# Attention and feed-forward block: output projections of the first two tiles made in parts among the units of attention

### Which function is being tuned?

```python
def attention(query, ctx, mask):             # 16 heads of 32
    q, k, v = query @ Wq + bq, ctx @ Wk + bk, ctx @ Wv + bv      # split into heads
    scores = where(mask == 0, -inf, q @ k.T * 32 ** -0.5)
    return softmax(scores) @ v @ Wo + bo

def bitlinear(x, w):                         # w ternary by its mean |w|, x int8 by its row's max |x|
    return einsum("bsi,oi->bso", act_quant(x), weight_quant(w))

x = x + attention(layernorm(x), ctx, mask)   # x: 16 x 224 x 512, ctx: 16 x 750 x 512
n = layernorm(x)
x = x + bitlinear(silu(bitlinear(n, w_gate)) * bitlinear(n, w_up), w_down)   # inner 2048
```

### What does the change do?

The projection of tiles 0 and 1 is cut into its four quarters (two matmul passes each in the records), which are issued behind units 1 to 5 by a table. The two sums now stand open side by side, so tile 1 gets bank 6; the turning of x, which uses bank 6, waits for the residual of tile 1. The total of the down weights moves to bank 5 and is made behind unit 6; VectorE makes the mean of it behind unit 7. Tiles 2 and 3 are projected as before.

```diff
     def total_of(self, m):
-        return self.c["bank"][6][:, 480 + CHUNKS * m:480 + CHUNKS * (m + 1)]
+        return self.c["bank"][5 if m == 2 else 6][:, 480 + CHUNKS * m:480 + CHUNKS * (m + 1)]
...
-        self.pT, self.pX, self.pG, self.pU, self.pD = bank[6], bank[7], bank[0:2], bank[2:4], bank[5]
+        self.pT, self.pX, self.pG, self.pU, self.pD = bank[6], (bank[7], bank[6], bank[7], bank[7]), bank[0:2], bank[2:4], bank[5]
...
     def project(self, pe, t):
+        for k in range(KC):
+            self.project_part(pe, t, k)
+
+    def project_part(self, pe, t, k):
+
         pe.wait_ge(self.c["wo_loaded"], 16)
         if self.att:
-            pe.wait_ge(self.att["o_taken"], QUADS if t < 2 else UNITS)
-        at_least(pe, self.x1_ready, t)
-        for k in range(KC):
-            ins = self.nc.tensor.matmul(self.pX[0:QT, :], self.c["oT"][:, k, t * QT:(t + 1) * QT], self.c["wo"][:, k, :],
-                                        start=(k == 0), stop=(k == KC - 1))
-        ins.then_inc(self.a_ready, 1)
+            pe.wait_ge(self.att["o_taken"], k + 1 if t < 2 else UNITS)
+            if t < 2:
+                pe.wait_ge(self.att["v_taken"], 2 * B)
+                pe.wait_ge(self.tern.mean_chain, 4)
+        if t >= 2:
+            pe.wait_ge(self.x1_ready, 1 if t == 2 else 3)
+        ins = self.nc.tensor.matmul(self.pX[t][0:QT, :], self.c["oT"][:, k, t * QT:(t + 1) * QT], self.c["wo"][:, k, :],
+                                    start=(k == 0), stop=(k == KC - 1), skip_group_check=True)
+        if k == KC - 1:
+            ins.then_inc(self.a_ready, 1)
 
     def turn_x(self, pe, t):
         pe.wait_ge(self.xq_ready, t + 1)
         at_least(pe, self.xq_placed, t)
-        pe.wait_ge(self.tern.mean_chain, 5)
+        pe.wait_ge(self.x1_ready, 2)
...
     def pe_early(self, pe, n):
-        if n == 4:
-            self.project(pe, 0)
-        if n == 5:
-            self.project(pe, 1)
-            self.tern.total(pe, 2)
+        for t, k in PROJECT_AFTER.get(n, ()):
+            self.project_part(pe, t, k)
         if n == 6:
             self.turn_x(pe, 0)
+            pe.wait_ge(self.att["o_taken"], 6)
+            self.tern.total(pe, 2)
...
         if n == 5:
             self.scaled(dve, 0)
             self.quantised(dve, 0)
-            self.tern.mean(dve, 2)
             self.residual(dve, 1)
         if n == 6:
             self.moments(dve, 1)
             self.scaled(dve, 1)
+        if n == 7:
+            self.tern.mean(dve, 2)
...
+PROJECT_AFTER = {1: ((0, 0),), 2: ((0, 1), (1, 0)), 3: ((0, 2),), 4: ((0, 3), (1, 1)), 5: ((1, 2), (1, 3))}
```

More of the change, by code:

```diff
@@ L343, in residual @@
         dve.wait_ge(self.x_biased, t + 1)
-        self.nc.vector.tensor_tensor(self.x1[t], self.pX[0:QT, :], self.x1[t], ALU.add).then_inc(self.x1_ready, 1)
+        self.nc.vector.tensor_tensor(self.x1[t], self.pX[t][0:QT, :], self.x1[t], ALU.add).then_inc(self.x1_ready, 1)
     def moments(self, dve, t):
@@ L953, in fast_phase @@
     p.window(sem)
-    ffn.att = {"o_taken": p.o_taken, "p_ready": p.p_ready}
+    ffn.att = {"o_taken": p.o_taken, "p_ready": p.p_ready, "v_taken": p.v_taken}
     with nc.Block() as block:
```

### What did one profiled run look like?

The page is one execution under the profiler, slowest core; times in us unless marked ns, Lnnn a source line. Parts: engine busy times, 40 slices in busy tenths (PEclk is TensorE's granted clock), DMA queues, the critical chain, the costliest instruction groups (busy, mean ns, idle before and its releaser), DMA issues.

```text
span 156.6 us, 2759 instructions; the slowest of 8 cores (154.4 to 156.8 us)
## 1 busy us (share of the span) xinstructions
PE 132.2 (84%) x1086; PEld 82.4 (53%) x1086; DVE 113.7 (73%) x211; ACT 89.2 (57%) x98; POOL 10.1 (6%) x20
## 2 busy tenths in 40 slices
PE   0659999898888999878999969997989889995840
PEld 0325768775565565445445534644555545663840
DVE  0068499846878889999979788499889895787120
ACT  6000678759589656999542752679933843844100
POOL 4002000008400000000010010010001000000000
PEclk9999999999999999999999999999999999999598
DMA  4999799999999958600000000000000020010220
GB/s 132 173 324 342 222 320 351 333 324 370 299 318 335 347 167 262 234 0 4 0 0 4 0 0 0 0 4 0 0 0 2 0 60 3 0 59 0 63 58 17
DMA packets 4053, 20.08 MB, mean 128 GB/s; under 512 B 601, under 2 KB 833, under 8 KB 2114
## 3 DMA queue, kind: packets, MB, share of 16 engines
q1 hardware_dynamic: 3906, 19.73, 39.5%
q10 hardware_dynamic: 128, 0.11, 0.3%
HBM read 18.92 MB, written 0.92 MB: 127 GB/s over the span
## 4 chain that ended last, share of the span: by engine, by line
PE 41%; DVE 25%; ACT 13%; issue 11%; DMA 6%; SPq 1%; DVEq 0%; ACTq 0%
DVE mx_kept L718 8%; PE banks L257 8%; PE banks L235 7%; DMA shared_kept<-in_kc 6%; ACT turning_kept L800 4%; PE banks L830 3%; PE banks L302 3%; PE banks L895 3%; PE banks L871 3%; DVE raw_kept L380 3%; ACT raw_kept L316 3%; PE banks L913 2%; PE banks L289 2%; ACT shared_kept L100 2%; PE banks L917 2%
## 5 line engine op out<-in xcount | busy, mean ns | idle before, releaser
L800 ACT ACTIVATE turning_kept<-banks,mcol_kept 96x896 f32<-96x896 f32 x16 | 15.2, 1003 | 10.4 <-PE banks L898 9.4
L718 DVE TENSOR_REDUCE mx_kept<-banks 112x8 f32<-112x1536 f32 x8 | 14.1, 1758 | 6.2 <-PE banks L871 6.2
L830 PE MATMUL banks<-shared_kept 128*128 128x384 f32 x32 | 12.8, 556 | 6.7 <-DMA shared_kept<-in_kc 6.7
L257 PE MATMUL banks<-gate_bf_kept,shared_kept 128*112 128x512 bf16 x64 | 16.6, 381 | 1.4 <-DVE raw_kept L380 1.4
L316 ACT ACTIVATE raw_kept<-banks,m_gu 112x512 f32<-112x512 f32 x16 | 11.0, 686 | 9.9 <-PE banks L257 9.8
L257 PE MATMUL banks<-up_bf_kept,shared_kept 128*112 128x512 bf16 x64 | 16.4, 379 | 0.0
L235 PE MATMUL banks<-wo_kept,wv_or_o_kept 128*112 128x512 f32 x32 | 14.7, 601 | 1.4 <-issue 1.4
L337 ACT ACTIVATE raw_kept<-raw_kept,m_hs 112x1024 int16<-112x1024 f32 x7 | 8.0, 1146 | 11.7 <-DVE m_hs L399 11.7
L380 DVE TENSOR_TENSOR raw_kept<-raw_kept,banks 112x512 f32<-112x512 f32 x16 | 10.9, 682 | 4.6 <-ACT raw_kept L316 4.6
L742 DVE RECIPROCAL rs_kept<-banks 128x224 f32<-128x224 f32 x8 | 12.4, 1550 | 1.6 <-PE banks L917 1.6
L830 PEld LDWEIGHTS banks<-shared_kept 128*128 128x128 f32 x32 | 6.8, 220 | 11.6 <-DMA shared_kept<-in_kc 7.3
(11 more groups left out here) (122 smaller groups left out, 242.9 us busy)
## 6 DMA issues: line engine op xcount, KB each, us to landing
raw_kept<-in_gate SPq DMA_DIRECT2D x4, 1024.0 KB, 19.4
raw_kept<-in_up SPq DMA_DIRECT2D x4, 1024.0 KB, 11.3
raw_kept<-in_down SPq DMA_DIRECT2D x4, 1024.0 KB, 7.2
shared_kept<-in_kc SPq DMA_DIRECT2D x4, 448.0 KB, 7.7
shared_kept<-in_wq SPq DMA_DIRECT2D x1, 1024.0 KB, 11.1
wv_or_o_kept<-in_wv SPq DMA_DIRECT2D x1, 1024.0 KB, 12.9
wo_kept<-in_wo SPq DMA_DIRECT2D x1, 1024.0 KB, 26.2
x_kept<-in_x SPq DMA_DIRECT2D x2, 448.0 KB, 7.7
```

Of the source, the lines that this page charges most:

```text
L257: ins = self.nc.tensor.matmul(pout[n % 2][0:QT, :], self.xqT[t % 2][:, k, :], w[:, k, n * 512:(n + 1) * 512], start=(k == 0), stop=(k == K ...
L718: self.nc.vector.tensor_reduce(out, self.pS.rearrange("q j (a k) -> q j a k", a=2), AX.X, ALU.max, negate=True).then_inc(self.max_done, 1)
L800: self.nc.scalar.activation(self.c["p"][n % 2][:, half], self.pE[:, :, half * SQ:(half + 1) * SQ], ACT.Exp, scale=SCALE, bias=self.c["mcol ...
L830: ins = self.nc.tensor.matmul(self.pK[m][:, 0:KEYS], self.c["wk"][:, k, m * P:(m + 1) * P], self.c["ctxT"][:, k, :], start=(k == 0), stop= ...
```

### What were the times without the change?

| | |
|---|---|
| median of 3 runs | 158.87 us (157.5 to 160.14) |
| the profiled execution's own time | 158.52 us |
| its span on the slowest core (core 4) | 156.8 us |
| spans of the eight cores | 154.4 to 156.8 us |
| granted TensorE clock, by core | 0.977 to 0.998 of full speed |
| busy share in the span: PE, DVE, ACT | 84%, 73%, 57% |
| chain that ended last, share by engine | PE 41%, DVE 25%, ACT 13%, issue 11%, DMA 6% |
| projection matmuls (L235), all 32 | 14.7 us busy, 601 ns each |

### What happened to the run time?

Run time went down by 0.67%.

The kernel after the change takes 157.24 us (median of 20 runs, 156.38 to 160.56), the kernel before beside it on the same chips 158.58 us. The ratio is 0.9933, with a 95% interval of 0.9914 to 0.9952, so the change brings 1.06 us (0.76 to 1.36): faster, by much less than 2%. The medians are of all runs and the ratio is of the fast ones alone, so 1.06 us is not the difference of the two medians, 1.34 us. The profiled execution has a span of 155.7 us on its slowest core (core 0), and the eight cores take 153.6 to 155.7 us.

What follows compares the result with a forecast made beforehand. TensorE, waiting for ScalarE and held by whole projections, then VectorE's chain from unit 5 to the third projection set the pace; 0.46 + 0.68, or 1.1 us, less 0.2 gives 0.9 net: 157.9 us, range 156.5 to 159.4.

Steps and rivals of the forecast that it cites:

- The main cause: VectorE's chain from unit 6's reciprocal through unit 7's product to the third projection: 0.46 + 0.68, or 1.1 us shorter.
- Six parts ahead of unit 5 are free: TensorE before unit 6's scores: six parts (5.5 us) replace four (3.66), idle gaps of 2.0 us fill, scores start unchanged.
- Unit 6 sooner by 1.85 us: TensorE behind unit 5: two parts (1.8 us) instead of four, so unit 6's weighting ends 1.85 us sooner, near 85.3.
- The 0.2 us taken off for changing operands: On TensorE: more frequent change of operands among the parts, 0.2 us deducted from the 1.1 us gain.
- the gross sum: On VectorE before unit 6's reciprocal: the mean's 0.46 us plus an idle 0.68, 1.1 us before the deduction.
- No later stage gives it back: Behind the third projection: no later stage should give back the 0.9 us net gain.
- The rival that did not come: Units 1 to 5: overfilled gaps and 0.2 us switches delay unit 5 over 1.1 us; 159.3 us, no separate chance.

### Why was the prediction right?

A unit of attention is four heads of one sequence: TensorE makes its scores and weights the values, and VectorE then takes a reciprocal and a product. A part is a quarter of the projection of tile 0 or 1. The mean is three small operations of VectorE for the down weights. The third projection is that of tile 2, which needs all eight units. Times in a kernel are counted from the first weighting of the same core, if nothing else is said.

The prediction said: two whole projections behind units 4 and 5 hold up the units; parts among the units cost nothing up to unit 6, VectorE's chain to unit 7 then gets shorter, and the third projection passes that on; 157.9 us, 0.9 us less than before. Measured are 157.24 us and a gain of 1.06 us (ratio 0.9933, interval 0.9914 to 0.9952). The forecast time was counted from 158.87 us, the median of three runs; beside the change the kernel before had 158.58 us, so the gains are what to compare.

**The main cause, shown.** The parts let TensorE weight unit 6 sooner by 1.89 us, and the mean is off VectorE's way to it. Between the reciprocals of units 5 and 6 VectorE's line of work fell from 6.52 to 5.30 us, that is by 1.22 us of the 1.28 us by which the third projection starts sooner (34.25 instead of 35.53 us after the first weighting, alike on all eight cores). Two moves share it. With the parts in place and the mean put back in its old place, the projection starts at 34.72 us: the parts bring 0.81 us (ratio to before 0.994, 0.989 to 0.999), as VectorE no longer waits 0.68 us for unit 6. With the mean late and the projections whole again it starts at 35.30 us: the mean's 0.46 us off VectorE bring nothing there (ratio 0.998, 0.995 to 1.002), as VectorE then waits 1.02 us for unit 6 instead of 0.68, and the 0.23 us gained are TensorE's. Together they bring 1.28 us, where the two singly bring 0.81 + 0.23 = 1.04. The mean's 0.46 us counts only once TensorE is ahead.

**Six parts ahead of unit 5 are free: right in the sum, not gap by gap.** The extra two parts were to fit into idle gaps of 0.34, 0.82 and 0.82 us. The weighting of unit 5 starts at 20.23 us against 20.28 before. On the way there the sum does not hold: each group of parts overfills its gap, and the weightings of units 3 and 4 start 1.64 and 1.79 us later than before. This was free because VectorE still had the up weights to do, which the prediction did not count: the sums of unit 4 lay ready for 1.78 us before and for 0.07 us now, and its reciprocal starts 0.08 us later, which the wait for unit 5 takes up (0.95 us before, 0.93 after). That slack is used up. With the same six parts all behind unit 4 the weighting of unit 5 starts at 21.88 us, 1.6 us later, the third projection at 35.90 us, and the kernel takes 1.006 times as long as before (0.999 to 1.013). So the idle gaps pay for the extra parts, and not the mere count of parts behind unit 5.

**Unit 6 sooner by 1.85 us: right.** It was two parts of 0.92 us; its weighting starts 1.89 us sooner. VectorE could use only 1.27 us of it, since its own work then sets the pace.

**The 0.2 us taken off for changing operands: mis-sized.** A part alone does cost more: in the chain of waits one part takes 1.04 us and a pair 1.90, so 0.86 for each part and 0.18 for each group. Six parts in four groups take 2 x 1.04 + 2 x 1.90 = 5.88 us, and back to back 5.33. But none of that reached VectorE at unit 5, so nothing had to be taken off. The trace shows 1.28 us where the sum had 0.46 + 0.68 = 1.14 gross and 0.9 net. Of the 0.14 us above the gross sum, 0.05 come from unit 5, and 0.08 from the closed wait: two VectorE instructions back to back overlap by that in the records (in core 0's timeline the residual of tile 1 ends at 87.91 us, and the reciprocal behind it starts at 87.83).

**A term left out.** The sum had the mean's 0.46 us on VectorE and left out its matmul on TensorE (0.12 us), which stood between tile 1's projection and unit 7's scores, and the wait of tile 0's projection for unit 3's product (about 0.1 us). With both gone and the projections whole, the weighting of unit 6 starts 0.24 us sooner, and that is all that the run with whole projections and the late mean gained. With the parts in place the matmul is not on the path, as VectorE is then the later one.

**No later stage gives it back: right.** From the third projection to the last down product the two kernels take 33.64 + 17.90 and 33.63 + 17.90 us. The late mean makes ScalarE idle 0.59 us before the down chunk, which VectorE and TensorE do not feel: the next gated product still waits for ScalarE, 1.99 us now and 2.44 before, which waits for TensorE.

**The rival that did not come.** The prediction's way to a loss was unit 5 late by over 1.1 us through the parts, and 159.3 us. Unit 5 came 0.05 us sooner. With six parts back to back behind unit 4 it came 1.6 us late, so the danger is real where no gap takes the parts up.

**A new wait, harmless.** Tile 1's sum is open beside tile 0's and so has the bank into which x is turned; turning x now waits for the residual of tile 1. TensorE idles 0.91 us there before it turns x and weights unit 7, but that weighting starts at 28.01 us and ends some 2.4 us before VectorE takes it up at 32.18 us. The Trainium skill, "PSUM — Partial Sum Buffer", section "The four PSUM rules", says that the output of one matmul takes at most one bank, which is 512 f32 columns. The residual of tile 1 reads 112x512 f32 from its bank, so each open sum fills one; no run here puts two into one.

**What stays open.** The traces say 1.28 us and the times 1.06 us, with an interval to 1.36. They agree within the interval; whether the rest is the starting phase and the clock at the end was not separated. In the two profiled executions the first weighting starts between 57.66 and 60.52 us, and the end takes up to 1.5 us longer on some cores than on others.

### What carries over to other kernels?

A sum whose terms become ready one by one can be cut into its terms and put into the idle gaps of the engine that makes it, if a bank is free to stay open; count the gaps ahead of the point where the next engine waits, not all of them, and count how long results lie ready for that engine, since a part that overfills its gap lives on that slack (1.78 us before, 0.07 after). Behind that point look for the engine that becomes the limit (here VectorE, after 0.7 us), since small work taken off it pays only behind that point: 0.46 us of mean was worth 0.47 with the parts and only lengthened a wait without them. And to compare two traces, measure from an event just ahead of the change: it gave the same 1.28 us on eight cores within 0.03 us, while the spans of the cores of one execution differ by 2 us.

### What was not expected of the hardware?

- **The clock at the end falls on some cores and not on others.** In one execution of the kernel before, the last 32 down matmuls take 5.37 us on cores 0, 2 and 4, 5.29 us on core 1 and 3.70 us on the other four, behind the same idle 0.75 us. Core 4, then core 3:

```profile
145.60 5.37 PE L302 MATMUL banks<-shared_kept,raw_kept 128*112 128x256 bf16 x32 [0.75 <-DVE raw_kept L411]
```

```profile
144.87 3.70 PE L302 MATMUL banks<-shared_kept,raw_kept 128*112 128x256 bf16 x32 [0.75 <-DVE raw_kept L411]
```

  Between the third projection and the end, cores 0, 1, 2 and 4 need 62.5 to 62.7 us and the others 61.1 to 61.3. After the change no core needs more than 61.4 in the profiled execution, but with the mean put back four cores again need 62.4 to 62.9, with the same work at the end. With six parts behind unit 4 it is three cores, and with the projections whole and the mean late, at a mean clock of 0.978 or more on every core, two. That is 1.5 us, more than the change brings, and it comes and goes with the core and the execution; whether the change makes it rarer is not shown. The granted clock from these matmuls to the end of the span is 0.68 of full speed on core 4 of the kernel before, and 0.84 on core 0 after the change, where they take 3.70 us. The Trainium skill, "TensorE: Matmul & The Clock Gate", section "What's actually happening", gives the clock gate two levels, 1.2 and 2.4 GHz. By that, these shares are means over both, and 5.37 us for what takes 3.70 at the higher level, less than twice, agrees.

- **Parts in several groups cost more than back to back.** Six parts in four groups add 5.88 us to TensorE's chain and back to back 5.33, which is 0.18 us for each group beyond the first. That matters where neither a gap nor a backlog of the next engine hides it.
